# SyncE waits for the scatters of token numbers one head later

### What is the reference?

```python
xn = _layernorm(x, axis=-1)
x = x + _L0_attn_ref(xn, ...) + _L0_ffn_ref(xn, ...)

# attention, per sequence and head
q = apply_rope(q); k = apply_rope(k)
w = jnp.einsum('bhqd,bhkd->bhqk', q, k * scale)
w = jax.nn.softmax(w, axis=-1)
o = jnp.einsum('bhqk,bhkd->bhqd', w, v)

# routed layer
scores = jnp.einsum('bsd,td->bst', x, jnp.sign(tile_sigs))
idx = jnp.argmax(scores, axis=-1)
all_out = jnp.einsum('bsd,tde->bste', x, W) + b[None, None]
out = jnp.take_along_axis(all_out, idx[:, :, None, None], axis=2)
```

### What was edited?

SP's wait for `ids_out` and the load of `token_of` that follows it stand no longer ahead of SP's loop over heads but at the end of the loop's first pass. They so come behind the moves of head 0, the loads of head 4, the spreading of head 0's reciprocals and the shift rows of head 2, and ahead of the moves of head 1. Nothing is added or taken away, and no other engine's list changes.

```diff
             load_shift(1, 1)
-            sp.wait_ge(ids_out, 16 * TILES)
-            sp.dma_start(token_of[:], id_dram.rearrange("(p n) a -> p (n a)", p=P)).then_inc(ids_in, 16)
             for slot in range(1, SLOTS):
...
                 if slot + 1 < SLOTS:
                     load_shift(slot + 1, (slot + 1) % HEAD_BUFS)
+                if slot == 1:
+                    sp.wait_ge(ids_out, 16 * TILES)
+                    sp.dma_start(token_of[:], id_dram.rearrange("(p n) a -> p (n a)", p=P)).then_inc(ids_in, 16)
```

### What did one profiled run look like?

How to read it: one execution, slowest core, us unless ns; L and a number is a source line. 1 busy time by engine, 2 the same in 40 slices (tenths; PEclk the granted TensorE clock), 3 DMA queues, 4 the chain that set the end, 5 groups by cost and what they waited for, 6 DMA issues and landing times. The chain is left out here.

```text
span 1539.0 us, 39159 instructions
## 1 busy us (share of the span) xinstructions
PE 1400.6 (91%) x13020; PEld 453.6 (29%) x13020; DVE 1223.2 (79%) x2624; ACT 1281.3 (83%) x1631; POOL 338.2 (22%) x421
## 2 busy tenths in 40 slices
PE   6786697799999899999999899989999999999999
PEld 3443122122222222222222222222222322222226
DVE  5776786598888788887888788878887888888803
ACT  4654587699999899998999899989998999988991
POOL 2565136100110011100110031001110211004661
PEclk9998598899999999999999999999999999999999
DMA  5453201211221112211221122111211122113443
GB/s 175 137 164 107 100 31 38 61 48 46 63 61 52 38 47 65 63 50 47 66 64 53 44 62 64 50 43 51 62 57 42 53 67 63 36 32 125 64 70 117
DMA packets 81277, 103.03 MB, mean 67 GB/s; under 512 B 24353, under 2 KB 64689, under 8 KB 80542
## 3 DMA queue, kind: packets, MB, share of 16 engines
q1 hardware_dynamic: 63180, 69.15, 13.7%
q0 software_dynamic: 13296, 27.35, 7.5%
q10 hardware_dynamic: 4578, 3.71, 0.9%
HBM read 69.84 MB, written 25.46 MB: 62 GB/s over the span
## 5 line engine op out<-in xcount | busy, mean ns | idle before, releaser
L1271 ACT ACTIVATE probs<-st_ps 128x1024 f32<-128x1024 f32 x1024 | 1017.9, 1038 | 38.9 <-PE st_ps L1485 21.7
L1298 DVE TENSOR_REDUCE chunk_max<-wide_ps 128x1 f32<-128x512 f32 x1234 | 819.8, 686 | 182.7 <-PE wide_ps L1475 174.0
L1500 PE MATMUL o_ps<-probs,vh 128*32 128x256 f32 x8192 | 664.7, 397 | 42.2 <-issue 16.8
L1485 PE MATMUL st_ps<-q_st,k_st 51*128 51x512 f16 x2048 | 640.8, 388 | 0.0
L1475 PE MATMUL wide_ps<-k_st,q_st 48*128 48x512 f16 x1234 | 441.1, 389 | 16.6 <-DVE chunk_max L1298 11.3
L1237 ACT ACTIVATE apart_abs<-wide_ps 128x512 f32<-128x512 f32 x371 | 225.1, 607 | 103.7 <-PE wide_ps L1475 90.8
L1475 PE MATMUL wide_ps<-f_st,q_st 48*128 48x512 f16 x742 | 289.5, 390 | 13.0 <-DVE chunk_max L1298 6.7
L1500 PEld LDWEIGHTS o_ps<-probs,vh 128*32 128x32 f32 x8192 | 162.3, 108 | 400.4 <-issue 331.8
L1304 DVE CUSTOM_DVE_ANT_0 fold_sum<-wide_ps,apart_abs 128x512 bf16<-128x512 f32 x371 | 252.5, 681 | 1.9 <-PE wide_ps L1475 1.9
L1475 PEld LDWEIGHTS wide_ps<-k_st,q_st 48*128 48x128 f16 x1234 | 111.5, 93 | 314.9 <-issue 209.0
L1175 POOL COPY vh<-v_sb 128x256 f32<-128x256 f32 x32 | 12.5, 396 | 811.6 <-ACT o_acc L1257 808.8
(11 more groups left out here) (150 smaller groups left out, 765.4 us busy)
## 6 DMA issues: line engine op xcount, KB each, us to landing
q_st<-qk_parts SPq DMA_DIRECT2D x192, 64.0 KB
k_st<-qk_parts SPq DMA_DIRECT2D x192, 64.0 KB
qk_parts<-parts SPq DMA_DIRECT2D x16, 512.0 KB, 3.5
ffn_sorted<-y_tile SPq DMA_DIRECT2D x40, 128.0 KB, 1.9
xn<-xn_sb SPq DMA_DIRECT2D x8, 512.0 KB, 3.3
o_t<-o_acc SPq DMA_DIRECT2D x128, 32.0 KB
rden_t<-rden SPq DMA_DIRECT2D x32, 128.0 KB, 2.7
v_sb<-in_L_attn_x_dram SPq DMA_DIRECT2D x4, 1024.0 KB, 10.1
```

The lines of the kernel that those rows point to most:

```text
L1271: nc.scalar.activation(probs[kt % P_BUFS][:, half * (L // 2):(half + 1) * (L // 2)], st_ps[half][:], ACT.Exp, scale=scale).then_inc(exp_do ...
L1298: nc.vector.tensor_reduce(maxima[:, qt, j:j + 1], wide_ps[k % WIDE][:], AX_X, ALU.max).then_inc(wide_read, 1)
L1485: mm = nc.tensor.matmul(st_ps[half][:, c * 512:(c + 1) * 512].rearrange("p (c q) -> p c q", c=2), k_st[u][HALF:HALF + RA, kt * P:(kt + 1) ...
L1500: last = nc.tensor.matmul(o_ps[VW * c:VW * (c + 1), half * OQ:(half + 1) * OQ], vh[u][:, kt, :], probs[kt % P_BUFS][:, q:q + OQ], start=(k ...
```

### What were the times without the change?

| | us |
|---|---|
| median of 3 runs | 1545.23 (1542.56 to 1546.31) |
| the profiled execution's own time | 1540.8 |
| its span, first to last instruction | 1539.0 |
| PE busy | 1400.6 (91%) |
| ACT busy | 1281.3 (83%) |
| DVE busy | 1223.2 (79%) |
| POOL busy | 338.2 (22%) |
| mean granted TensorE clock | 0.963 of full speed |

### What was expected?

PE, busy 91% of the span, was taken as the bound, with gains only where it stops or runs slowly. 21.7 us in head 1 plus 0.7 in head 2 gave 22.4, from 1545.2 to 1522.8 us; range 1518 to 1530.

### Did it help?

The edit saved 1.5% of the run time.

| | before | with the change |
|---|---|---|
| median, us | 1543.89 (4 runs, 1539.77 to 1546.31) | 1519.99 (4 runs, 1517.66 to 1521.72) |
| profiled span, us | 1539.0 | 1517.5 |
| PE busy, us | 1400.6 | 1395.4 |
| mean granted clock | 0.963 | 0.970 |

The ratio is 0.9847, 95% interval 0.982 to 0.9874: 23.6 us (19.5 to 27.8) of 1543.9 are gone. The predicted time was 1522.8, from a gain of 22.4. Of the 2.8 us between it and the 1520.0 measured, 1.3 are the median before, which was taken as 1545.2 and came out as 1543.9 with a fourth run.

A forecast was written before the change was run, and what follows sets the result against it.

The forecast's parts named there:

- What bounds the kernel: PE busy 91% of the span; waits of 8.4 us (DVE), 10.3 (PE) and 31.3 (SP) form one chain.
- First stop gone, 14.9 us in hand: Head 1: denominators there by 240.2, DVE ready at 255.11, so the 8.35 us stop of PE goes wholly.
- Second stop gone: Head 2's shift rows there at 263.5, PE wants them at 266.2; the 10.27 us stop goes, 2.7 in hand.
- the bound of 22.2: Time in us from a head's first stack load to the landing of the reciprocals, kept from the earlier trace.
- The sum: Head 1's milestone 21.7 us earlier, plus 0.7 us from head 2 at full clock: 22.4 us gained.
- the half clock: TensorE granted 0.50 after each stop; 3.8 us of the gain for both stops, 22.4 - 18.6.
- the rival in which only the idle times return: PE lost its clock in head 1 for another reason; gain only 18.6 us, 1526.6; chance 0.03.
- Token load free: SP reaches the load at 262.4, scatters landed by then; costs SP 0.4 us; POOL has the table about 264.4.
- Cover of the table: Head 4's fetches done at 274.0, needed about 346: 72 us of cover; without it 1 us per us late.
- Head 3's rows, 2.9 us in hand: Head 3's shift rows there at 301.3, PE wants them at 304.2; the double fetch may use up the 2.9.
- the double fetch: POOL's fetches of heads 4 (264 to 274) and 5 (274 to 283) back to back, overlapping head 5's loads.
- The slower rival: Scatters stretched, SP late for head 1's moves; old time if landed at 294.1, 1553 at four times; chance 0.03, slower half 0.015.

The follow-up runs named there:

- the two lateness runs: Changed kernel with POOL's scatters begun 18 us later, 1528.09 us, and 36 us later, 1545.57 us.

### Why was the prediction right, and where it was not?

- *What bounds the kernel.* Right: the three waits were one chain, and the run with the wait between moves and loads shows both its links.
- *First stop gone, 14.9 us in hand.* Right that it goes. The moves went out with the copy's end, and DVE didn't wait at 252.91. But the eight moves took 236.75 - 230.67 = 6.1 us to issue and not the 5.0 of the sum, so by estimate 13.8 us were in hand.
- *Second stop gone.* Right. Counted from the copy of head 0, the rows of head 2 were expected to be issued at 28.3 us and were at 28.1; the reciprocals landed 20.3 us behind the first load, inside the bound of 22.2 from the earlier trace rows. The prediction says that heads 2 and 3 both ran with a chain of 22.2; the trace of before has that only where the fetches of two tiles were issued beside or just ahead of the loads, and 19.7 in the following head (337.08 to 356.81), which has the fetch of one. The moves' extra 1.1 us were made up by the chain's being shorter here than the bound.
- *The sum.* 22.4 predicted, 23.0 in the milestones. Of the difference, 0.2 us is head 1 (from reciprocal to copy 267.77 - 252.91 = 14.86 and not 15.0, and DVE was ready 22.85 after the copy and not 22.9) and 0.3 head 2, which took 37.71 and not the 38.00 of head 3. Head 3 was not quite undisturbed: with the loop written out it took 37.7 too, so 0.3 us of its 38.0 go with the entry into the hardware loop behind it. What came back beside the idle times, put down to the half clock, was 23.0 - 18.6 = 4.4 us and not 3.8; so the rival in which only the idle times return falls.
- *Token load free.* Right: reached 30.3 us after the copy (expected 30.2), without a wait; POOL had the table at 32.2 (expected 32.2). That last agreement is partly luck: 262.4 + 1.6 is 264.0 and not the 264.4 of the sum, and the load took 262.23 - 260.33 = 1.9 us and not 1.6.
- *Cover of the table.* 72 us were named, with 1 us of cost for each us behind it. Right in the outcome, too small in size: a delay of 38 us cost nothing that can be told, and one of 77 us, 5 beyond the cover, cost 0.3 us in head 4 at most. The sum had all fetches of head 4 done at its start, while PE waits only for its first tile, which it turned at 351.3 in that run. Where the cover ends wasn't found.
- *Head 3's rows, 2.9 us in hand.* This step missed: 0.1 us was left. Two terms were mis-sized. The eight moves took 274.76 - 268.38 = 6.4 us to issue and not 5.0, and loads with two heads' fetches took 23.4 us to the landing of the reciprocals and not 22.2. Another 0.4 us went since PE came earlier than reckoned, mostly by the 0.3 of head 2. The 5.0 had been taken from the one head in which SP came late; the next head of the kernel before took 298.42 - 292.45 = 6.0:

```profile
292.45 2.43 SPq L200 DMA_DIRECT2D o_t<-o_acc  x4
...
298.42 0.66 SPq L172 DMA_DIRECT2D q_st<-qk_parts  x1
```

In heads 0 to 2 of all runs, moves that go out with the copy's end took 5.4 to 6.4 us, and those of an SP that is 6 us late or more took 5.0; why isn't shown. The second term was the double fetch: without fetches beside these loads it was 20.6 and 20.5 us (the table one and two heads later), and with the fetches begun earlier by POOL's own load 21.9 and 22.9. It cost the kernel nothing, by a margin that a trace hardly resolves.
- *The slower rival.* The mechanism is as told, but its price was set too low. By its rule, 22.4 us of cost for 23.4 of lateness, moves that are 6.0 us late would cost 5.7, and less with 2.9 us in hand; they cost 8.2 in head 2. The 2.9 us weren't there, and the landing time, taken as fixed, grew to 25.9 us. By an estimate between the two lateness runs (6.0 late, 8.2 lost; 23.2 late, 26.1 lost), the old time is reached at about 20 us of lateness and not at 23.4. It didn't come about since the last scatter landed only up to 3.2 us later behind its issue than the 2.1 of before.
- The Trainium skill's rule that DMAs of sync and gpsimd run on the same engines and interleave ("DMA: Bandwidth & Descriptors", "Issuing engines are not separate DMA queues") agrees with the scatters that took 43.6 us beside stack loads and 41.7 alone, and with the loads that took longer beside the double fetch. The Trainium skill's statement that each DMA engine consumes descriptors in ring order ("DMA: Bandwidth & Descriptors", "Queues, rings and completion order") agrees with the store that lands in 1.8 us with no loads ahead of it and in 12.3 and 13.3 with them.

### What carries over to other kernels?

In an engine's in-order list a wait costs what stands behind it, counted up to the first thing that another engine needs, through the DMA queue too: here moves and stack loads both had to come ahead of the wait, and moving it past the first alone bought about a fifth (4.5 of 23.0 us). Here a wait was free where what it waited for was already there; put it at such a place, and count the slack of the next cycle as well, with the transfers that the move pushes together. If a producer can read its own result back, try giving it the wait (the same time here, and more in hand); and look for a period in the milestones (here every fourth head, 4 us longer) before tuning what is inside one.

### What did the runs show of the hardware?

- A small store issued behind 15 stack loads on SP's queue landed 12.3 us after its issue, with the DMA engines busy for 0.13 to 0.14; with no loads ahead of it, and POOL's fetches beside it, it landed in 1.8 us.
- Indirect scatters hold their issue pace of 1.27 us each beside stack loads; the last landing moves from 2.1 to 4.0 and 5.3 us behind its issue. In the run with late scatters it was 2.9 with no stack load issued in the last 25 us, so the loads aren't the only cause.
- Each jump back of the hardware loop held PE up to 3.8 us and lengthened the head by 4.2 to 4.8 us (43.9 to 44.5 against 39.7), five times; the granted clock was 0.64 from 506 to 509 us, behind the first of these stops. Written out, the program has no such stop, and the longer code cost nothing that shows.
- Open: single heads took 1 to 3 us longer in some executions (head 1 40.6 and 39.2 us in two of them, where nothing yet differed for PE). What causes that wasn't settled.
